# Both convolution groups of a step back to back, in the two halves of the same two PSUM banks

## The chip, the cores and the metric

The kernel runs on all 8 cores of one Trainium2 chip. Each core takes one half (64 rows and one row of margin) of one of four images. The metric is the device time of the slowest core in microseconds (us). Before the change it is 506.71 us, the median of three runs (506.60 to 506.91).

## The reference

For x of shape (4, 128, 128, 512), that is image, channel, row and time, with H = 256:

```python
ms = mean(x * x, axis=channel)
y = x * rsqrt(ms + 1e-6) * g[None, :, None, None]
ab = einsum('oc,bcft->boft', w_in, y) + b_in        # 128 -> 512 channels
a, b = ab[:, :H], ab[:, H:]
y = a * sigmoid(b)
y = depthwise_conv(y, w_dw, 3 x 3, rows centred, time causal) + b_dw
y = silu(y)
out = x + einsum('co,boft->bcft', w_out, y) + b_out  # 256 -> 128 channels
```

## The kernel before, in words

A core handles its 64 output rows as 32 pairs. A "front" m is the pair of input rows that reaches one row further than pair m. All matrix products are done in three passes over a high and a low part of each operand, which gives nearly full float32 accuracy at the rate of the short type: `xn_hi`, `xn_lo` and so on are these parts. ScalarE (ACT) copies out a high part, GpSimd (POOL) subtracts it to get the low part.

The 256 hidden channels are split in two halves of 128, and their depthwise convolution is done in two ways. Half 1 is done on VectorE (DVE): ScalarE writes the first of nine taps into the PSUM tile `p_tap` (`first_tap`), and DVE adds the other eight one after the other (`tap`, L987), the last into `z1`; then ScalarE makes silu of it (`silu_taps`, tile `s`). Half 0 is done on TensorE (PE) as a product with a block matrix: `move_y` turns the gated rows by DMA into the tile `yb`, `block_high` and `block_low` split it, and `conv(u)` (L1233 to L1251) multiplies a group of it. There are 64 such groups, two for each pair. One group is 36 matmuls, of 64 rows each: two tiles of 64 rows work side by side in two banks, so the 36 stand as 18 couples. `silu_block(u)` reads the group's two tiles from PSUM into `zb`, `move_z` turns them back by DMA into the tile `z`, and `z0_high` and `z0_low` split that.

The rest of a step, for front m: `square` and `sum_squares` with `mean_squares` give the mean of squares, which a small DMA gathers (`ms_sb`), POOL raises to the power -1/2 (`inverse_rms`), and two DMAs spread over the partitions (`rinv_b`); POOL multiplies (`normalise`), and `xn_high` and `xn_low` split. `project_b` makes one row of b in a single bank `p_b`, so each must wait for the `tanh` on ScalarE that reads the one before; `half_up` turns tanh into sigmoid. `project_a` makes a in `p_a`, and DVE multiplies it with the sigmoid: `gate0` for half 0, `gate1` (L969) for half 1, which begins a step on DVE. `project_s1` and `project_z0` make the output rows in `p_o` from both halves, and `add_residual` adds x. `z0_high` can write its single buffer only when `project_z0` has finished with the pair before.

All orders are written out by hand, one list for each engine: a head (up to s = 7), a loop over s = 8 to 29 (22 steps, one pair each), and a tail from s = 30. An engine takes its instructions strictly in that order, and so do the DMA queues of SyncE (SP). Semaphores join the lists. In the loop of before, the two groups of a step, `conv(2 * s - 6)` and `conv(2 * s - 5)`, stand apart. Both use the first 256 columns of the two banks of `p_c`; the second 256 columns of the first bank are `p_norm`, where the sum of squares goes. So a group has to wait until `silu_block` has read the one before it. The last groups alternate between `p_c` and `p_a` (`SPARE`).

Eight tap positions in DVE's rolling buffer `y1` are such that in one step of three the middle row's taps have to be done as two instructions each, on DVE and in `first_tap` on ScalarE ("split" below).

Of the kernel before, what the change touches and what calls it, by code (L numbers as in the profile page):

```python
# [12 lines left out]
TILES = 2  # L13
# [6 lines left out]
B_ALT = 14  # L20
PLAIN = 2
# [4 lines left out]
def conv_block(nc, x, params, w_in_t, w_out_t, out):  # L26
# [3 lines left out]
    PAIRS = F // ROWS  # L30
# [5 lines left out]
    TB = T // PH  # L36
# [63 lines left out]
    with ctx:  # L100
# [128 lines left out]
        def _(sp):  # L229
# [138 lines left out]
            for s in range(8, 30):  # L368
                gather_ms(s + 3)
                load(s + 4)  # L370
                move_z(*((s - 3, 0) if s % 2 == 0 else (s - 4, 1)))
                move_z(*((s - 4, 1) if s % 2 == 0 else (s - 3, 0)))
                send_rinv(s + 3)
                store(s - 6, 1)
                store(s - 5, 0)
                spread_rinv(s + 3)
                move_y(s + 1)
            move_z(PAIRS - 5, 0)
            store(PAIRS - 7, 0)
# [22 lines left out]
            store(PAIRS - 2, 1)
# [7 lines left out]
        def _(pool):  # L410
# [112 lines left out]
            for s in range(8, 30):  # L523
                s1_low(s - 5)
                z0_low(s - 5)
                normalise(s + 2)
                inverse_rms(s + 3)
                block_low(s)
                xn_low(s + 2)
            s1_low(PAIRS - 7)  # L530
            z0_low(PAIRS - 7)
            normalise(PAIRS)
            block_low(PAIRS - 2)
            xn_low(PAIRS)
            s1_low(PAIRS - 6)
# [11 lines left out]
        def _(act):  # L547
# [52 lines left out]
            def silu_block(u):  # L600
# [3 lines left out]
                act.wait_ge(blk_ready, u + 1)  # L604
# [172 lines left out]
            for s in range(8, 30):  # L777
                square(s + 3)
                s1_high(s - 5)
                z0_high(s - 5)  # L780
                silu_block(2 * s - 6)
                half_up(s, 1)
                tanh(s + 1, 0, 0)
                mean_squares(s + 3)
                first_tap(s - 2)
                tanh(s + 1, 0, 1)
                silu_taps(s - 3)
                silu_block(2 * s - 5)
                block_high(s)
                xn_high(s + 2)  # L790
                tanh(s + 1, 1, 0)
                half_up(s + 1, 0)
                tanh(s + 1, 1, 1)
            s1_high(PAIRS - 7)
            half_up(PAIRS - 2, 1)
            z0_high(PAIRS - 7)
            silu_block(UNITS_OF_CONV - 10)
            tanh(PAIRS - 1, 0, 0)
            s1_high(PAIRS - 6)
            tanh(PAIRS - 1, 0, 1)  # L800
            first_tap(PAIRS - 4)
            half_up(PAIRS - 1, 0)
            tanh(PAIRS - 1, 1, 0)
            silu_block(UNITS_OF_CONV - 9)
            block_high(PAIRS - 2)
            xn_high(PAIRS)
            tanh(PAIRS - 1, 1, 1)
            silu_taps(PAIRS - 5)
            half_up(PAIRS - 1, 1)
            tanh(PAIRS, 0, 0)  # L810
            z0_high(PAIRS - 6)
            silu_block(UNITS_OF_CONV - 8)
            s1_high(PAIRS - 5)
            tanh(PAIRS, 0, 1)
            first_tap(PAIRS - 3)
            half_up(PAIRS, 0)
            silu_block(UNITS_OF_CONV - 7)
            block_high(PAIRS - 1)
            tanh(PAIRS, 1, 0)
            silu_block(UNITS_OF_CONV - 6)  # L820
            silu_taps(PAIRS - 4)
# [21 lines left out]
        def _(dve):  # L843
# [252 lines left out]
            for s in range(8, 30):  # L1096
# [397 lines left out]
```

## Time and profile before

The profiled execution took 508.1 us; its slowest core, core 6, has a span of 506.3 us from its first to its last instruction, so 1.8 us lie outside the span. The spans of the other cores are 502.3 to 505.1 us.

| what | core 6 |
|---|---|
| PE busy | 475.8 us, 94% |
| DVE busy | 471.5 us, 93% |
| ACT busy | 437.8 us, 86% |
| POOL busy | 413.6 us, 82% |
| DMA, 16 engines | 62.1% of their time |
| POOL, mean of one: normalise L445, inverse rms L437, block_low L460 | 2412, 1676, 2202 ns |
| share of the chain that ended last | PE 79%, DMA 6%, POOL 5%, ACT 4%, DMA issue 2%, DVE 1% |

Busy shares are averages over the whole span. The chain is followed back from the last instruction: at each step to what released it, or, when nothing did, to the instruction ahead of it on its engine. Times such as 213.30 are us from the start of the span. In a row of the timeline, the bracket says how long the engine sat idle and what ended that.

### The profile page before, as it was taken

What the parts mean: (1) busy time and instruction counts of PE and PEld (TensorE: products, weight loads), DVE (VectorE), ACT (ScalarE), POOL (GpSimd) and SP (SyncE); (2) the same over time, 40 slices, a digit from 0 to 9 for tenths busy, and PEclk for the clock granted to TensorE, in tenths of its full rate; (3) what the DMA queues carried; (4) which work ended last, traced back from release to release, by engine and by line L of the source; (5) the groups of instructions that cost most, each with busy time, mean ns of one, the idle gap of its engine ahead of it and who ended that gap; (6) DMA issues with size and microseconds to landing.
All of it is one profiled execution on the core that took longest, in us unless ns stands there. A gap on an engine that the chain in (4) does not pass through costs nothing.

```text
span 506.3 us, 10477 instructions; the slowest of 8 cores (502.3 to 506.3 us)
## 1 busy us (share of the span) xinstructions
PE 475.8 (94%) x3738; PEld 360.5 (71%) x3738; DVE 471.5 (93%) x472; ACT 437.8 (86%) x587; POOL 413.6 (82%) x204
## 2 busy tenths in 40 slices
PE   3876898999999999999999998999999999999886
PEld 3344676777877777777877776778777777778672
DVE  4679998999999999999999998999999999989996
ACT  3488997999999999999999989999999999977741
POOL 2528788879999999999999979999999998975550
PEclk9999999999999999999999999999999999999999
DMA  8255465566578667767787786657667666544445
GB/s 223 75 168 139 125 164 127 170 144 188 172 210 192 180 195 191 173 193 167 193 208 163 191 174 171 192 165 195 166 210 192 192 175 187 138 128 119 96 107 205
DMA packets 66959, 85.61 MB, mean 169 GB/s; under 512 B 16860, under 2 KB 50396, under 8 KB 66908
## 3 DMA queue, kind: packets, MB, share of 16 engines
q1 hardware_dynamic: 66300, 84.31, 62.1%
q10 hardware_dynamic: 608, 0.64, 0.5%
q8 instruction: 30, 0.49, 0.4%
q14 instruction: 21, 0.17, 0.2%
HBM read 33.80 MB, written 16.90 MB: 100 GB/s over the span
## 4 chain that ended last, share of the span: by engine, by line
PE 79%; DMA 6%; POOL 5%; ACT 4%; issue 3%; SPq 2%; DVE 1%; POOLq 0%; ACTq 0%
PE p_c L1248 27%; PE p_b L1166 16%; PE p_a L1166 15%; PE p_o L1292 8%; PE p_o L1277 8%; PE p_c L1179 3%; DMA xr<-x 2%; POOL yb_lo L460 2%; DMA ms_sb<-ms_row 1%; DMA z<-rinv_dram 1%; POOL xn L445 1%; ACT zb L609 1%; ACT sig L573 1%; SPq L295 1%; PE p_tap L1196 1%
## 5 line engine op out<-in xcount | busy, mean ns | idle before, releaser
L987 DVE SCALAR_TENSOR_TENSOR p_tap<-y,par,p_tap 128x1024 f32<-128x1024 f32 (+1 forms) x244 | 290.4, 1198 | 9.5 <-ACT p_tap L620 4.9
L1248 PE MATMUL p_c<-yb_hi,block_lo 64*128 64x256 f32 x744 | 111.8, 295 | 4.0 <-POOL yb_lo L460 4.0
L1248 PE MATMUL p_c<-yb_hi,block_hi 64*128 64x256 f32 x744 | 105.6, 278 | 0.0
L1248 PE MATMUL p_c<-yb_lo,block_hi 64*128 64x256 f32 x744 | 105.5, 278 | 0.0
L573 ACT ACTIVATE sig<-p_b,bin_half 128x512 f32<-128x512 f32 x123 | 84.0, 683 | 11.2 <-PE p_b L1166 9.0
L1248 PEld LDWEIGHTS p_c<-yb_hi,block_lo 64*128 64x128 f32 x744 | 70.8, 185 | 26.6 <-issue 21.0
L460 POOL TENSOR_TENSOR yb_lo<-yb,yb_hi 128x1024 fp32r<-128x1024 f32 x32 | 70.5, 2202 | 16.8 <-ACT yb_hi L589 16.5
L476 POOL TENSOR_TENSOR z_lo<-z,z_hi 128x1024 fp32r<-128x1024 f32 x30 | 72.0, 2398 | 12.4 <-ACT z_hi L657 12.4
L468 POOL TENSOR_TENSOR s_lo<-s,s_hi 128x1024 fp32r<-128x1024 f32 x30 | 72.3, 2409 | 11.8 <-ACT s_hi L640 11.8
L445 POOL TENSOR_TENSOR xn<-xr,rinv_b 128x1024 f32<-128x1024 f32 x29 | 70.0, 2412 | 8.4 <-DMA rinv_b<-rinv_dram 8.0
L581 ACT ACTIVATE sig<-sig,half 128x1024 f32<-128x1024 f32 (+1 forms) x66 | 75.1, 1138 | 0.3
L437 POOL TENSOR_TENSOR rinv<-ms_sb,neg_half 128x8 f32<-128x8 f32 (+1 forms) x33 | 55.3, 1676 | 20.0 <-DMA ms_sb<-ms_row 12.1
L1248 PEld LDWEIGHTS p_c<-yb_lo,block_hi 64*128 64x128 f32 x744 | 71.2, 185 | 0.0
L1248 PEld LDWEIGHTS p_c<-yb_hi,block_hi 64*128 64x128 f32 x744 | 71.1, 185 | 0.0
L452 POOL TENSOR_TENSOR xn_lo<-xn,xn_hi 128x1024 fp32r<-128x1024 f32 x29 | 70.0, 2413 | 1.4 <-ACT xn_hi L563 1.4
L609 ACT ACTIVATE zb<-p_c,par 128x256 f32<-128x256 f32 x124 | 51.5, 467 | 11.0 <-PE p_c L1248 9.9
L1166 PE MATMUL p_b<-xn_hi,win_lo 128*128 128x512 f32 x123 | 51.9, 422 | 6.6 <-ACT sig L573 3.6
L1166 PE MATMUL p_a<-xn_hi,win_lo 128*128 128x512 f32 x130 | 54.0, 415 | 4.0 <-DVE y L954 3.1
L1166 PE MATMUL p_a<-xn_lo,win_hi 128*128 128x512 f32 x130 | 50.9, 392 | 0.0
L1166 PE MATMUL p_a<-xn_hi,win_hi 128*128 128x512 f32 x130 | 50.8, 391 | 0.0
L969 DVE SCALAR_TENSOR_TENSOR y<-p_a,par,sig 128x512 f32<-128x512 f32 x65 | 45.7, 746 | 3.2 <-PE p_a L1166 2.7
L620 ACT ACTIVATE p_tap<-y,par 128x1024 f32<-128x1024 f32 (+1 forms) x42 | 37.7, 913 | 12.6 <-DVE z L987 11.3
(125 smaller groups left out, 932.8 us busy)
## 6 DMA issues: line engine op xcount, KB each, us to landing
yb<-y SPq DMA_DIRECT2D x132, 128.0 KB, 4.3
xr<-x SPq DMA_DIRECT2D x32, 512.0 KB, 5.3
out<-xr SPq DMA_DIRECT2D x64, 256.0 KB, 2.8
rinv_b<-rinv_dram SPq DMA_DIRECT2D x30, 512.0 KB, 5.7
z<-zb SPq DMA_DIRECT2D x240, 64.0 KB, 2.5
y<-zb SPq DMA_DIRECT2D x12, 64.0 KB, 2.3
z<-rinv_dram SPq DMA_DIRECT2D x1, 512.0 KB, 6.5
ms_sb<-ms_row SPq DMA_DIRECT2D x31, 4.0 KB
```

Of the source, the lines that this page charges most:

```text
L437: nc.gpsimd.tensor_tensor(rinv[:, m % 2, begin:], ms_sb[:, m % 2, begin:], neg_half[:, begin:], ALU.pow).then_inc(rinv_ready, 1)
L445: nc.gpsimd.tensor_tensor(xn[:, :], front(m), factor(m), ALU.mult).then_inc(xn_ready, 1)
L452: nc.gpsimd.tensor_tensor(xn_lo[:, m % 2, :], xn[:, :], xn_hi[:, m % 2, :].bitcast(fp32), ALU.subtract).then_inc(xn_lo_ready, 1)
L460: nc.gpsimd.tensor_tensor(yb_lo[:, s, :, 1:1 + TB], yb[:, :, :], yb_hi[:, s, :, 1:1 + TB].bitcast(fp32), ALU.subtract).then_inc(yb_lo_read ...
L468: nc.gpsimd.tensor_tensor(s1_lo[:, m % 2, :, :, :], s1[:, m % 2, :, :, :], s1_hi[:, m % 2, :, :, :].bitcast(fp32), ALU.subtract).then_inc( ...
L476: nc.gpsimd.tensor_tensor(z0_lo[:, :, :], z0[:, m % 2, :, :], z0_hi[:, :, :].bitcast(fp32), ALU.subtract).then_inc(z0_lo_ready, 1)
L573: nc.scalar.activation(sig[:, h, r, :], b_bank(n), ACT.Tanh, bias=bin_half[:, HB + h:HB + h + 1], scale=0.5).then_inc(tanh_ready, 1)
L581: nc.scalar.activation(s, s, ACT.Identity, bias=half[:, 0:1], scale=0.5).then_inc(sig_ready, 1)
L609: nc.scalar.activation(zb[:, 2 * g // G, t, g % (G // 2), :], conv_bank(u, t), ACT.Silu, bias=bblk[:, t * G + g:t * G + g + 1]).then_inc(z ...
L987: last = nc.vector.scalar_tensor_tensor(out=after[:, r:r + n, :], in0=y1[:, at:at + n, kw:kw + T], scalar=wdw[:, kh * KW + kw:kh * KW + kw ...
L1166: ins = nc.tensor.matmul(psum, w, v, start=i == 0, stop=i == len(todo) - 1)
L1248: last = nc.tensor.matmul(conv_bank(u, t), w[rows, g, dp, dj, :], v[rows, (QUAD * k + dp) % BLOCK_SLOTS, g, dj:dj + TB], start=i == 0, sto ...
```

## The change

The constant `MERGED = 8` names the first step in which the two groups of a step are issued one right behind the other. From there on the odd group goes into the second 256 columns of the same two banks. The last two groups, 62 and 63, do the same in the two banks of `p_a`. ScalarE must not read a bank while PE writes it, so `silu_block` of an even group now waits for both groups (`u + 2`), and PE asks only ahead of an even group whether the banks have been read. `sum_squares`, whose result shares a bank with the odd group, waits for one tile more. All other differences are in the five hand-written lists, from s = 8 to the end: the order of the same calls. The head is the same.

```diff
+MERGED = 8
...
-    SPARE = UNITS_OF_CONV - 3
+    FIRST_UNIT = 2 * MERGED - 6
+    SPARE = UNITS_OF_CONV - 2
 
     def conv_bank(u, t):
-        return (p_a if u >= SPARE and u % 2 else p_c)[:, t, 0:TB]
+        at = TB if u >= FIRST_UNIT and u % 2 else 0
+        return (p_a if u >= SPARE else p_c)[:, t, at:at + TB]
+
+    def units_read(m):
+        return 2 * m - 11 if m >= MERGED + 3 else 2 * m - 12
...
             for s in range(8, 30):
+                store(s - 6, 1)
+                move_z(*((s - 3, 0) if s % 2 == 0 else (s - 4, 1)))
                 gather_ms(s + 3)
...
-                act.wait_ge(blk_ready, u + 1)
+                act.wait_ge(blk_ready, u + 2 if u >= FIRST_UNIT and u % 2 == 0 else u + 1)
...
                 tap(s - 2, 3)
+                gate0(s + 1)
                 tap(s - 2, 4)
-                gate0(s + 1)
                 tap(s - 2, 5)
+                tap(s - 2, 6)
                 add_residual(s - 5, 1)
-                tap(s - 2, 6)
                 tap(s - 2, 7)
...
-                    pe.wait_ge(zb_ready, TILES * (2 * m - 12) + 1)
+                    pe.wait_ge(zb_ready, TILES * units_read(m) + 1)
...
-                elif u >= 1:
-                    pe.wait_ge(zb_ready, TILES * (u if u < SPARE else u - 1))
-                if u < SPARE:
+                elif u <= FIRST_UNIT or u % 2 == 0:
+                    if u >= 1:
+                        pe.wait_ge(zb_ready, TILES * u)
                     pe.wait_ge(ms_read, min((u + 11) // 2, FRONTS - 1) - DIRECT + 1)
...
-            for s in range(8, 30):
+            for s in range(MERGED, 30):
+                conv(2 * s - 6)
+                conv(2 * s - 5)
                 project_z0(s - 6, 1)
-                conv(2 * s - 6)
+                project_b(s + 1, 0, 0)
                 project_a(s, 1)
-                project_b(s + 1, 0, 0)
                 sum_squares(s + 3)
+                project_b(s + 1, 0, 1)
                 project_s1(s - 5, 0)
-                project_b(s + 1, 0, 1)
-                conv(2 * s - 5)
                 project_z0(s - 5, 0)
                 project_b(s + 1, 1, 0)
                 project_a(s + 1, 0)
+                project_b(s + 1, 1, 1)
                 project_s1(s - 5, 1)
-                project_b(s + 1, 1, 1)
```

Three lists show it. First PE, at the end of the first group of a step in the loop. `p_c` rows are the group's matmuls (x2: the two tiles side by side), `p_a` rows `project_a`, `p_b` rows `project_b`, `p_o` rows with `z_` `project_z0`. Before:

```order
L1248 MATMUL p_c<-yb_hi,block_lo 128x256 x2
L1248 MATMUL p_c<-yb_hi,block_hi 128x256 x2
L1248 MATMUL p_c<-yb_lo,block_hi 128x256 x2
L1166 MATMUL p_a<-xn_hi,win_lo 128x512
L1166 MATMUL p_a<-xn_hi,win_hi 128x512
L1166 MATMUL p_a<-xn_lo,win_hi 128x512
L1166 MATMUL p_a<-xn_hi,win_lo 128x512
L1166 MATMUL p_a<-xn_hi,win_hi 128x512
L1166 MATMUL p_a<-xn_lo,win_hi 128x512
L1166 MATMUL p_b<-xn_hi,win_lo 128x512
```

Now the end of the step's second group, the 36th row of `p_c` in succession where before there were 18:

```order
L1254 MATMUL p_c<-yb_hi,block_lo 128x256 x2
L1254 MATMUL p_c<-yb_hi,block_hi 128x256 x2
L1254 MATMUL p_c<-yb_lo,block_hi 128x256 x2
L1298 MATMUL p_o<-z_hi,wout_lo 128x512
L1298 MATMUL p_o<-z_hi,wout_hi 128x512
L1298 MATMUL p_o<-z_lo,wout_hi 128x512
L1172 MATMUL p_b<-xn_hi,win_lo 128x512
L1172 MATMUL p_b<-xn_hi,win_hi 128x512
L1172 MATMUL p_b<-xn_lo,win_hi 128x512
L1172 MATMUL p_a<-xn_hi,win_lo 128x512
```

`project_z0` of the pair before and one `project_b` now stand between the groups and `project_a` of half 1, for which `gate1` waits.

Second ACT, most of one step of the loop. `xsq` is `square`, `s_hi` `s1_high`, `z_hi` `z0_high`, `zb` `silu_block`, `sig<-sig` `half_up`, `sig<-p_b` `tanh`, `ms_row` `mean_squares`, `p_tap` `first_tap`, `s<-z` `silu_taps`, `yb_hi` `block_high`. Before:

```order
L554 ACTIVATE xsq<-xr 128x1024
L640 ACTIVATE s_hi<-s 128x1024
L657 ACTIVATE z_hi<-z 128x1024
L609 ACTIVATE zb<-p_c,par 128x256 x2
L581 ACTIVATE sig<-sig,half 128x1024
L573 ACTIVATE sig<-p_b,bin_half 128x512
L597 ACTIVATE ms_row<-p_c,eps 128x256
L620 ACTIVATE p_tap<-y,par 128x1024
L573 ACTIVATE sig<-p_b,bin_half 128x512
L631 ACTIVATE s<-z,par 128x1024
L609 ACTIVATE zb<-p_c,par 128x256 x2
L589 ACTIVATE yb_hi<-yb 128x4x256
```

Now:

```order
L587 ACTIVATE sig<-sig,half 128x1024
L560 ACTIVATE xsq<-xr 128x1024
L615 ACTIVATE zb<-p_c,par 128x256 x2
L663 ACTIVATE z_hi<-z 128x1024
L615 ACTIVATE zb<-p_c,par 128x256 x2
L579 ACTIVATE sig<-p_b,bin_half 128x512
L626 ACTIVATE p_tap<-y,par 128x1024
L595 ACTIVATE yb_hi<-yb 128x4x256
L579 ACTIVATE sig<-p_b,bin_half 128x512
L603 ACTIVATE ms_row<-p_c,eps 128x256
L587 ACTIVATE sig<-sig,half 128x1024
L579 ACTIVATE sig<-p_b,bin_half 128x512
```

Between the first `silu_block` and the second `tanh` there now stand `z0_high`, the second `silu_block`, the first `tanh`, `first_tap` and `block_high`.

Third SP, one step of the loop. `z<-zb` is `move_z`, `yb<-y` `move_y`, `rinv_dram` `send_rinv`, `rinv_b` `spread_rinv`, `out<-xr` a store. Before:

```order
L252 DMA ms_sb<-ms_row 128x1x8
L240 DMA xr<-x 128x1024
L295 DMA z<-zb 64x1x256 x8
L262 DMA rinv_dram<-rinv 128x8
L303 DMA out<-xr 128x512 x2
L271 DMA rinv_b<-rinv_dram 128x1024
L283 DMA yb<-y 32x4x256 x4
```

Now:

```order
L309 DMA out<-xr 128x512
L301 DMA z<-zb 64x1x256 x4
L258 DMA ms_sb<-ms_row 128x1x8
L246 DMA xr<-x 128x1024
L301 DMA z<-zb 64x1x256 x4
L309 DMA out<-xr 128x512
L268 DMA rinv_dram<-rinv 128x8
L289 DMA yb<-y 32x4x256 x4
L277 DMA rinv_b<-rinv_dram 128x1024
```

The four moves of y now stand ahead of the transfer that spreads 1/rms, and one set of four moves of z ahead of the gathering of the mean squares.

## Rows read from the trace of the kernel before

**Rows 1.** Busy time by stretch, core 6, ten steps: stretch, its length, then engines.
```profile
core 6: us, PE busy (x) PEld busy (x) DVE busy (x) ACT busy (x) POOL busy (x), PEclk, DMA share, GB/s
149.69:292.04 142.35, 142.35 (x1163) 110.01 (x1162) 139.57 (x139) 136.48 (x186) 133.41 (x61) 1.00 0.72 186
```

**Rows 2.** Chain of waits that ended last, core 6: start us, us, what.
```profile
203.09 1.36 PE p_a L1166 x6
...
297.79 6.64 DMA ms_sb<-ms_row
```

**Rows 3.** Timeline of DVE, core 1: start us, us, instruction, count.
```profile
128.57 1.40 DVE L969 SCALAR_TENSOR_TENSOR y<-p_a,par,sig 128x512 f32<-128x512 f32 x2
...
442.20 1.41 DVE L969 SCALAR_TENSOR_TENSOR y<-p_a,par,sig 128x512 f32<-128x512 f32 x2
...
484.29 1.28 DVE L987 SCALAR_TENSOR_TENSOR z<-y,par,p_tap 128x1024 f32<-128x1024 f32 x1
...
486.82 1.29 DVE L987 SCALAR_TENSOR_TENSOR p_tap<-y,par,p_tap 128x1024 f32<-128x1024 f32 x1
...
497.15 1.28 DVE L987 SCALAR_TENSOR_TENSOR z<-y,par,p_tap 128x1024 f32<-128x1024 f32 x1
```

**Rows 4.** Timeline of PE, core 6, one group and its neighbours.
```profile
212.97 0.40 PE L1166 MATMUL p_b<-xn_lo,win_hi 128*128 128x512 f32 x1
213.30 0.39 PE L1248 MATMUL p_c<-yb_hi,block_lo 64*128 64x256 f32 x2
213.52 0.28 PE L1248 MATMUL p_c<-yb_hi,block_hi 64*128 64x256 f32 x2
...
215.40 0.28 PE L1248 MATMUL p_c<-yb_lo,block_hi 64*128 64x256 f32 x2
215.61 0.50 PE L1292 MATMUL p_o<-z_hi,wout_lo 128*128 128x512 f32 x1
...
216.41 0.40 PE L1166 MATMUL p_b<-xn_hi,win_lo 128*128 128x512 f32 x1
...
219.18 0.47 PE L1166 MATMUL p_b<-xn_hi,win_lo 128*128 128x512 f32 x1
219.49 0.40 PE L1166 MATMUL p_b<-xn_hi,win_hi 128*128 128x512 f32 x1
```

**Rows 5.** Timeline of ACT, core 6, same step.
```profile
212.76 1.12 ACT L620 ACTIVATE p_tap<-y,par 128x1024 f32<-128x1024 f32 x1 [0.44 <-DVE z L987]
213.82 0.67 ACT L573 ACTIVATE sig<-p_b,bin_half 128x512 f32<-128x512 f32 x1
...
215.72 0.84 ACT L609 ACTIVATE zb<-p_c,par 128x256 f32<-128x256 f32 x2
216.45 1.06 ACT L589 ACTIVATE yb_hi<-yb 128x1024 fp32r<-128x1024 f32 x1
217.40 1.05 ACT L563 ACTIVATE xn_hi<-xn 128x1024 fp32r<-128x1024 f32 x1
218.35 0.69 ACT L573 ACTIVATE sig<-p_b,bin_half 128x512 f32<-128x512 f32 x1
218.92 1.16 ACT L581 ACTIVATE sig<-sig,half 128x1024 f32<-128x1024 f32 x1
```

**Rows 6.** Timeline of PE, core 6, tail: last matmul of `project_z0`.
```profile
438.70 0.39 PE L1292 MATMUL p_o<-z_lo,wout_hi 128*128 128x512 f32 x1
```

**Rows 7.** Timeline of ACT, core 6, tail: `z0_high` behind it; a split `first_tap`.
```profile
439.21 1.06 ACT L657 ACTIVATE z_hi<-z 128x1024 fp32r<-128x1024 f32 x1 [0.64 <-PE p_o L1292]
...
458.01 1.30 ACT L620 ACTIVATE p_tap<-y,par 128x512 f32<-128x512 f32 x2
459.25 1.14 ACT L581 ACTIVATE sig<-sig,half 128x1024 f32<-128x1024 f32 x1
```

**Rows 8.** Timeline of PE, core 1: first matmul of step 8.
```profile
122.20 0.39 PE L1292 MATMUL p_o<-z_hi,wout_lo 128*128 128x512 f32 x1
```

**Rows 9.** Busy time by stretch, core 1, tail from `gate1(30)` to the last tap.
```profile
442.20:497.15 54.95, 50.32 (x435) 39.57 (x435) 52.48 (x52) 35.77 (x50) 30.97 (x14) 1.00 0.47 129
```

**Rows 10.** Tile `rinv_b`, core 6, 130 to 440 us: its 22 transfers.
```profile
DMA to landing us min/median/max: 4.6/5.8/9.2
```

More of the change, by code:

```diff
@@ L401, in _ @@
             store(PAIRS - 2, 0)
+            store(PAIRS - 4, 1)
             store(PAIRS - 2, 1)
@@ L777, in _ @@
             for s in range(8, 30):
+                s1_high(s - 5)
+                half_up(s, 1)
                 square(s + 3)
-                s1_high(s - 5)
+                silu_block(2 * s - 6)
                 z0_high(s - 5)
-                silu_block(2 * s - 6)
-                half_up(s, 1)
+                silu_block(2 * s - 5)
                 tanh(s + 1, 0, 0)
+                first_tap(s - 2)
+                block_high(s)
+                tanh(s + 1, 0, 1)
                 mean_squares(s + 3)
-                first_tap(s - 2)
@@ L786, in _ @@
-                tanh(s + 1, 0, 1)
+                half_up(s + 1, 0)
+                tanh(s + 1, 1, 0)
                 silu_taps(s - 3)
-                silu_block(2 * s - 5)
-                block_high(s)
+                tanh(s + 1, 1, 1)
                 xn_high(s + 2)
[L791 to L794, printed above, removed]
             half_up(PAIRS - 2, 1)
             z0_high(PAIRS - 7)
+            s1_high(PAIRS - 7)
@@ L797, in _ @@
+            s1_high(PAIRS - 6)
             silu_block(UNITS_OF_CONV - 10)
             tanh(PAIRS - 1, 0, 0)
-            s1_high(PAIRS - 6)
+            first_tap(PAIRS - 4)
+            silu_block(UNITS_OF_CONV - 9)
             tanh(PAIRS - 1, 0, 1)
-            first_tap(PAIRS - 4)
+            block_high(PAIRS - 2)
+            tanh(PAIRS - 1, 1, 0)
+            tanh(PAIRS - 1, 1, 1)
             half_up(PAIRS - 1, 0)
-            tanh(PAIRS - 1, 1, 0)
-            silu_block(UNITS_OF_CONV - 9)
@@ L805, in _ @@
-            block_high(PAIRS - 2)
             xn_high(PAIRS)
-            tanh(PAIRS - 1, 1, 1)
             silu_taps(PAIRS - 5)
             half_up(PAIRS - 1, 1)
+            z0_high(PAIRS - 6)
+            first_tap(PAIRS - 3)
+            s1_high(PAIRS - 5)
+            block_high(PAIRS - 1)
             tanh(PAIRS, 0, 0)
-            z0_high(PAIRS - 6)
             silu_block(UNITS_OF_CONV - 8)
-            s1_high(PAIRS - 5)
             tanh(PAIRS, 0, 1)
-            first_tap(PAIRS - 3)
@@ L816, in _ @@
             half_up(PAIRS, 0)
+            silu_taps(PAIRS - 4)
+            tanh(PAIRS, 1, 0)
             silu_block(UNITS_OF_CONV - 7)
[L818 to L821, printed above, removed]
             z0_high(PAIRS - 5)
-            silu_block(UNITS_OF_CONV - 5)
             tanh(PAIRS, 1, 1)
             half_up(PAIRS, 1)
+            s1_high(PAIRS - 4)
+            first_tap(PAIRS - 2)
             block_high(PAIRS)
-            first_tap(PAIRS - 2)
@@ L1424, in _ @@
             project_z0(PAIRS - 5, 0)
-            project_a(PAIRS, 1)
             project_s1(PAIRS - 5, 1)
+            project_z0(PAIRS - 5, 1)
             conv(UNITS_OF_CONV - 4)
-            project_z0(PAIRS - 5, 1)
             conv(UNITS_OF_CONV - 3)
             conv(UNITS_OF_CONV - 2)
+            conv(UNITS_OF_CONV - 1)
             project_s1(PAIRS - 4, 0)
```

94 lines of the change are left out of this document (46 added, 48 removed).

## The prediction, made before the changed kernel ran

> **What bounds the kernel now.** I read the busy times by stretch first. In ten steps of the loop PE is busy for all of 142.35 us, DVE for 139.57, ACT for 136.48 and POOL for 133.41 [rows 1]. PE sets the pace, but the next engine is only 2% behind. The chain of waits says the same: through the loop it is PE after PE, with one break, a gathering transfer that took 6.64 us to land and held core 6 back for about 2 us [rows 2]. Then I took the length of a step from the start of `gate1` on core 1, which has no such break: (442.20 - 128.57) / 22 = 14.26 us a step [rows 3]. Last, the timeline of PE shows what a step spends on changing between the 64-row matmuls of a group and the 128-row matmuls around it.
>
> **What the change removes.** A couple of a group's matmuls follows the one before it after (215.40 - 213.52) / 16 = 0.1175 us; a 128-row matmul of 512 columns follows after 1.36 / 6 = 0.23 [rows 2, 4]. Going into a group, the steps are 0.33 (212.97 to 213.30) and 0.22 (213.30 to 213.52), so 0.10 + 0.10 too much. Coming out they are 0.21 (215.40 to 215.61) and then 0.80 for three where 0.69 is the rule, so 0.09 + 0.11 too much [rows 4]. A group costs 0.40 us in such changes. Two groups in one piece pay it once: 0.40 us less PE work in each of 22 steps, 8.8 us in all.
>
> By the Trainium skill a change of tiling mode drains TensorE (TensorEngine Tiling (Array Packing), Key Properties); taken alone, this rule would give the whole 8.8 us back, 497.9 us. The rows agree with the drain, and the next part shows why I don't count it as gained.
>
> **What comes late next: a loop through ACT and PE.** `p_b` is one bank, so the third `project_b` of a step waits for the second `tanh`. In ACT's new list that `tanh` stands behind `silu_block` of the even group (which now waits for both groups), `z0_high`, the other `silu_block`, the first `tanh`, `first_tap` and `block_high`. Behind that `project_b` PE has only a fixed list up to the next groups. I walk round once, in us from the first matmul of the pair of groups:
>
> - Pair of groups: 0.22 and then 34 couples at 0.1175 = 4.22 to its last couple.
> - The `silu_block` could begin 0.32 later (215.40 to 215.72) and takes 0.73 [rows 4, 5]: 5.27. But `z0_high` also needs `project_z0` of the pair before, now right behind the groups: 0.21 to its first matmul, 0.80 - 0.23 = 0.57 to its last, and 0.51 from there to `z0_high` (438.70 to 439.21) [rows 6, 7]: 4.22 + 1.29 = 5.51.
> - ACT then has no gap: `z0_high` 0.95 (as the same form in 216.45 to 217.40), `silu_block` 0.73, `tanh` 0.57, `first_tap` 1.06 (212.76 to 213.82), `block_high` 0.95 [rows 5]. The second `tanh` starts at 9.77.
> - From the start of a `tanh` to the `project_b` that waited for it: 0.83 (218.35 to 219.18) [rows 4, 5]: 10.60. Without the wait PE would be there at about 10.2 (4.22, 0.21, 0.80, nine matmuls and three more at 0.23 = 2.76, the sum of squares with its two changes about 0.8, six at 0.23 = 1.4).
> - PE to the next pair: 0.31 for the first matmul after a wait (219.18 to 219.49), two at 0.23, twelve at 0.23, and 0.10 for going into the group: 3.63 [rows 4]. Sum 14.23.
>
> In a split step `first_tap` takes 1.24 (458.01 to 459.25) instead of 1.06 [rows 7]; 7 of the 22 steps are split. Mean: 14.23 + 7 x 0.18 / 22 = 14.29 us, against 14.26 before. So PE's 0.40 us turn into a wait in front of one `project_b`. 22 steps take 314.3 us instead of 313.6: +0.7. Every hand-over is uncertain by about 0.05, so the loop by 1.1 us either way. DVE needs at least 139.57 / 10 = 13.96 busy a step [rows 1], a little more with its hand-overs and split steps; it stays just below this loop, so its reordered list changes nothing.
>
> **Entering the loop.** The head is the same until PE reaches step 8 at 122.20 on core 1 [rows 8]. The groups go in there about 0.10 later, and `gate1(8)` must wait for `project_a`, now behind the whole pair: 4.22 + 0.21 + 0.80 + 0.69 + five matmuls at 0.23, 1.15, + 0.43 for the hand-over (matmul start to reader; the bounds are the 0.32 and 0.51 above) = 7.50. So `gate1(8)` is at 129.8 instead of 128.57 [rows 3]: +1.2. Since loop and phase are counted from there, `gate1(30)` comes 0.7 + 1.2 = 1.9 us later.
>
> **The tail.** From `gate1(30)` to the last tap core 1 takes 54.95 us, of which DVE is busy 52.48 [rows 9]. About 0.8 of the rest is what DVE always loses between dependent taps; 1.7 are waits for a projection, a first tap or an output row. In the new lists the groups come earlier and in pairs and the residual adds later, so I expect these 1.7 to go. One new wait comes: between the last tap of pair 30 and the next tap stood two residual adds, and this took 2.53 us (484.29 to 486.82) [rows 3], which is what the `first_tap` between them needs; now one add stands there, 1.20 + 0.66, so about 0.7 is waited. Net -1.0, with bounds of -1.7 (all waits gone) and +1.5 (a projection for DVE late once more by as much as these 1.7, with the 0.7 on top, less what the earlier groups give).
>
> **Other edits at nothing:** the wait of `sum_squares` for one tile more is met at 5.51 + 0.95 + 0.5 = 7.0, and PE is there at 7.4; if that cover went, its 0.4 would be swallowed by the wait at 10.2. The separate stores and POOL's new order lie beside PE; POOL is busy 13.3 of 14.3 us.
>
> **Sum.** +1.9 - 1.0 = +0.9. The profiled execution has 508.1 us, of which 1.8 lie outside the span of core 6. That span has the delayed transfer, 2 us; cores 0 and 1 (505.1 us) have none and stand for the usual run, as 505.1 + 1.8 = 506.9 is near the median 506.7. By that core: 505.1 + 0.9 + 1.8 = 507.8, less the 0.2 by which the median is lower: 507.6. Bounds of the sum: 507.6 - 1.1 - 0.7 = 505.8 and 507.6 + 1.1 + 2.5 = 511.2. I take 507.4, a little below, as one of the hand-overs was read from the tail only.
>
> **Rivals.**
> 1. Faster: the loop above is shorter than I add up (a hand-over that is in part hidden, `z0_high` not waiting), and DVE sets the pace. For it: DVE's 13.96 is 0.3 below PE today and the sum has nine terms; against it: every term is a start-to-start time. A step would be about 14.08 (13.96 and 0.12 for split steps), 0.18 less than before, so -4.0 over 22 steps; with +1.2 and -1.0 the time is 506.7 - 3.8 = 502.9. The Trainium skill's rule leads to the same time (Perfetto Trace Analysis, Identifying the Most-Contended Engine: optimise the engine of highest occupancy first): by it the 0.40 would count until the next engine is full.
> 2. Slower: 1/rms comes late. `spread_rinv` now stands behind four moves of y. In the same clock `inverse_rms` ends at about 16.0, the sending takes 0.5, the four moves 2.5, so the spreading goes out at 19.2, and lands 5.8 later in the median, 9.2 at most [rows 10]: 25.0 to 28.4. POOL wants it when `block_low` is done, at 12.1 + 14.3 = 26.4. It decides from a landing time of 7.2. Were the transfer typically 0.2 us over what POOL's and ACT's slack take up, the loop is 0.2 longer: +4.4, so 511.8. For it: ACT and POOL have only about 0.5 us slack a step. Against it: the median leaves 1.4.
> 3. The change doesn't do what it says: the changes of mode stay, because a wait falls between the two groups. The list shows 36 rows in succession and no wait ahead of the odd group but one long met; then the step is 0.2 longer, 511.
>
> **Chances.** The loop as added up 0.56; rival 1 0.22; rival 2 0.17; rival 3 0.05. About 0.2% (1.0 us) is what a measurement of this kernel can tell from no change, so "the same" is 505.7 to 507.7. Of the first case 0.05 fall below, 0.34 inside, 0.17 above; with rival 1 below, rival 2 above and rival 3 split: faster 0.27, same 0.36, slower 0.37. The forecast's own range is 505.8 to 509.5; over all cases 503.0 to 511.0, which leaves about 2 in 10 outside.
>
> **What would show it.** Right: a step of 14.2 to 14.4 us in the loop, PE no longer busy throughout but idle or slowed about 0.4 us a step before the third `project_b`, released by ACT; two couples at 0.22 fewer per step; `gate1(8)` 1.2 us later; the waits of DVE in the tail gone except one for `first_tap`. Rival 1 is right if a step is near 14.08, DVE has no waits and PE waits for DVE. Rival 2 is right if POOL's `xn` waits for `rinv_b` in most steps. The prediction is wrong in its main step if the wait for `tanh` is absent though the step isn't shorter.

## The result, and the profile after

The changed kernel takes 510.97 us (median of 4 executions, 509.96 to 511.05) against 506.65 us of the kernel before, measured beside it (4 executions, 505.64 to 506.91). The ratio is 1.0087, 95% interval 1.0074 to 1.0100: it is slower by 4.3 us. The forecast was 507.4 us with a range of its own of 505.8 to 509.5, which the measured time is above; "slower by over 0.2%" had a chance of 0.37 there. All means and ratios below leave out executions in which the cores of a die ran over 1% longer at a lower granted clock.

The profiled execution took 511.05 us; its slowest core is core 3 with a span of 509.2 us, and the others have 504.9 to 507.6 us. The page of that core, its busy times, the granted clock in 40 slices, and the engines of the chain of waits:

```profile
PE 472.9 (93%) x3738; PEld 363.3 (71%) x3738; DVE 472.1 (93%) x472; ACT 437.2 (86%) x587; POOL 413.8 (81%) x204
...
PEclk9999799999999999999999999999999999999988
...
PE 59%; ACT 15%; issue 12%; DMA 3%; DVE 3%; POOL 3%; SPq 2%; POOLq 0%; ACTq 0%
```

PE is busy 2.9 us less than before (core 3 against core 6) and the chain lies on PE for 59% instead of 79%; ACT has gone from 4% to 15%. PE no longer sets the pace alone. Ten steps of the loop on core 3 (columns as in [rows 1]), and the waits of the loop, 130 to 440 us (us in total, times, longest):

```profile
150.38:293.52 143.14, 139.83 (x1160) 110.05 (x1160) 139.75 (x139) 135.73 (x185) 132.62 (x61) 1.00 0.62 184
```

```profile
PEld p_b L1172 <- issue: 26.0, 43, 1.7
...
PE p_b L1172 <- ACT sig L579: 7.6, 23, 1.3
...
DVE p_tap L993 <- ACT p_tap L626: 1.7, 7, 0.5
ACT p_tap L626 <- DVE z L993: 0.9, 1, 0.9
```

In [rows 1] PE was busy for all of 142.35 us. Now ten steps take 143.14 us, of which PE is idle 3.3; the idle time ends once a step with the `tanh` (`sig`) in front of a `project_b` (`p_b`), 7.6 us in the whole loop or 0.35 a step. DVE waits 1.7 us in the whole loop.

The cores don't enter the loop at the same time, so I compare stretches and not spans. Core 3 had the same head in both kernels (`gate0(8)` at 121.59 and 121.55 us), which makes its stretches the books of the change. The last column has all eight cores at the entry, the six in each kernel whose loop had no single step lengthened by something else, as a late transfer, and the tails in which the clock did not fall:

| stretch, core 3 | before | after | difference | forecast | all cores, before and after |
|---|---|---|---|---|---|
| to `gate1(8)` | 127.14 | 129.47 | +2.33 | +1.2 | `gate0(8)` to `gate1(8)` 5.56, 7.88 to 7.93 |
| 22 steps | 313.70 | 315.37 | +1.67 | +0.7 | 14.25 to 14.26 a step, 14.33 to 14.34 |
| tail | 63.99 | 64.41 | +0.42 | -1.0 | 62.9, 62.4, where the clock did not fall |
| sum | 504.83 | 509.25 | +4.42 | +0.9 | |

### The profile page after: what moved, and what is told of

It reads as the page before. It is cut to its first block, busy times and chain, and to the rows that moved or that the text cites. A ratio compares the mean times of both kernels' runs of the same rounds, so it can differ in the third digit from the quotient of the medians.

```text
span 509.2 us, 10450 instructions; the slowest of 8 cores (504.9 to 509.2 us)
## 1 busy us (share of the span) xinstructions
PE 472.9 (93%) x3738; PEld 363.3 (71%) x3738; DVE 472.1 (93%) x472; ACT 437.2 (86%) x587; POOL 413.8 (81%) x204
## 4 chain that ended last, share of the span: by engine, by line
PE 59%; ACT 15%; issue 12%; DMA 3%; DVE 3%; POOL 3%; SPq 2%; POOLq 0%; ACTq 0%
PE p_c L1254 26%; PE p_b L1172 10%; PE p_a L1172 9%; PE p_o L1298 6%; ACT p_tap L626 5%; ACT sig L579 5%; PE p_o L1283 4%; ACT zb L615 4%; DMA xr<-x 1%; DVE p_tap L993 1%; DMA z<-rinv_dram 1%; SPq L301 1%; POOL xn L451 1%; SPq L289 1%; POOL yb_lo L466 1%
## 5 line engine op out<-in xcount | busy, mean ns | idle before, releaser
L1254 PE MATMUL p_c<-yb_hi,block_lo 64*128 64x256 f32 x744 | 110.4, 290 | 0.8 <-POOL yb_lo L466 0.6
L1254 PE MATMUL p_c<-yb_hi,block_hi 64*128 64x256 f32 x744 | 106.7, 280 | 0.0
L1254 PEld LDWEIGHTS p_c<-yb_hi,block_lo 64*128 64x128 f32 x744 | 72.0, 187 | 14.7 <-issue 13.4
L1254 PEld LDWEIGHTS p_c<-yb_lo,block_hi 64*128 64x128 f32 x744 | 72.3, 188 | 0.0
L1254 PEld LDWEIGHTS p_c<-yb_hi,block_hi 64*128 64x128 f32 x744 | 72.2, 188 | 0.0
L1172 PE MATMUL p_b<-xn_hi,win_lo 128*128 128x512 f32 x123 | 53.8, 437 | 13.2 <-ACT sig L579 10.2
L1172 PE MATMUL p_a<-xn_hi,win_lo 128*128 128x512 f32 x130 | 52.0, 400 | 5.7 <-DVE y L960 4.7
L1172 PEld LDWEIGHTS p_b<-xn_hi,win_lo 128*128 128x128 f32 x123 | 23.1, 187 | 42.3 <-issue 35.1
```

The source lines that it names most:

```text
L1172: ins = nc.tensor.matmul(psum, w, v, start=i == 0, stop=i == len(todo) - 1)
L1254: last = nc.tensor.matmul(conv_bank(u, t), w[rows, g, dp, dj, :], v[rows, (QUAD * k + dp) % BLOCK_SLOTS, g, dj:dj + TB], start=i == 0, sto ...
```

## Experiments

Each kernel was timed beside the kernel before, on the same chip. "Mean core" is the mean span over all cores and timed executions, which moves less by chance than the slowest core; "two falls" is the share of the cores whose granted clock over the span was under 0.9955. One fall to the lower level leaves 0.996 to 0.997, so these cores had two or more, as a rule one in the head and one in the tail. The kernels ran on three chips; the kernel before had a mean core of 503.8 to 503.9 us on each.

| kernel | ratio, interval | us | mean core | two falls | step | `gate0(8)` to `gate1(8)` | tail without a fall |
|---|---|---|---|---|---|---|---|
| before | 1 | 507 | 503.8 | 0.18 to 0.27 | 14.25 | 5.56 | 62.9 |
| after | 1.0087, 1.0074 to 1.0100 | 510.97 | 506.8 | 0.31 | 14.33 | 7.91 | 62.4 |
| loop_only | 1.0075, 1.0047 to 1.0103 | 511.68 | 507.7 | 0.21 | 14.32 | 7.91 | 62.7 |
| tail_only | 1.0036, 1.0016 to 1.0056 | 509.21 | 505.5 | 0.60 | 14.29 | 5.56 | 62.3 |
| z0_ahead | 0.9994, 0.9973 to 1.0015 | 507.29 | 503.2 | 0.31 | 14.13 | 6.82 | 62.3 |
| half_z_high | 1.0028, 1.0003 to 1.0052 | 508.24 | 504.2 | 0.34 | 14.14 | 7.90 | 62.3 |
| tail_filled | 1.0094, 1.0074 to 1.0114 | 511.63 | 507.1 | 0 | 14.33 | 7.91 | 62.4 |
| entry_z0 | 1.0093, 1.0078 to 1.0108 | 511.66 | 507.5 | 0.28 | 14.35 | 6.83 | 62.4 |
| z0_ahead_old_tail | 1.0009, 0.9988 to 1.0031 | 508.15 | 503.1 | 0.17 | 14.13 | 6.83 | 62.65 |
| half_z_high_before | 1.0002, 0.9988 to 1.0016 | 507.04 | 503.7 | 0.17 | 14.25 | 5.56 | 62.9 |
| z0_ahead_filled | 0.9978, 0.9962 to 0.9994 | 506.31 | 502.3 | 0.06 | 14.15 | 6.82 | 62.35 |
| before_filled | 0.9988, 0.9972 to 1.0004 | 506.61 | 503.4 | 0.01 | 14.25 | 5.56 | 62.93 |
| sums_early | 1.0246, 1.0223 to 1.0270 | 519.80 | 516.5 | 0 | 14.76 | 8.15 | 62.4 |

The step is a 22nd of the loop on the least disturbed cores of the profiled execution. In the kernels with the shorter step these are few, 1 to 3 of 8, as most cores had some steps longer by 0.3 us or more. The mean of all eight cores is 14.28 before, 14.34 after, 14.26 in `half_z_high_before`, 14.21 in `half_z_high`, 14.18 in `z0_ahead`, 14.19 with the old tail and 14.21 in `z0_ahead_filled`. In some of the longer steps a transfer came late (POOL waited up to 1.9 us for `rinv_b` on core 7 of `z0_ahead`); for the others the cause is not shown.

**Which part costs.** `loop_only` has the new lists for steps 8 to 29 and the old ones behind, `tail_only` the reverse.

> The changed loop (s = 8 to 29, groups 10 to 53 in pairs) with the tail of the kernel before. Theory A (two thirds of the loss are the loop and its entry, one third is the tail with its slow clock): a step of 14.33 us, gate1(8) 1.2 to 1.6 us later, the tail again 62.9 us on a core without a slow clock; total 506.7 + 1.7 + 1.3 = 509.7 us. Rival B (the loss is made in the tail, where the clock falls on more cores): 507.5 us or less.

> The loop of the kernel before with the changed tail (groups 54 to 63 in pairs). Theory A: steps of 14.26 us as before, the tail about 62.4 us on a core whose clock stays up and 63.5 to 64.5 where it falls, total 507.0 to 508.0. Rival B: 509 us or more. If the slow clock in the tail is only chance and not made by the new order, 506.2.

The loop and its entry alone are as slow as the whole change, 2 us slower than expected; 1 us of that is the entry, which took 2.3 us more and not 1.2 to 1.6. The tail alone also costs 0.4%. That is more than its theory said (507.0 to 508.0), and its time is the one that the rival named (509 or more), though its 62.3 us without a fall of the clock are less than before. Two things make the cost. The pair of groups that now opens the tail delays `gate1(30)`: it waits 0.77 us for `project_a` on core 2, whose clock didn't fall, and the last step of the loop takes 14.95 to 14.99 us on every core instead of 14.1, which the tail's 0.6 us doesn't make up for. In the table this hides in the step of 14.29. And 7 of the 8 cores of its profiled execution fell to the lower clock, some twice, and had tails of 63.2 to 65.5 us.

**The loop through ACT and PE.** `half_z_high` leaves out half of the copy `z0_high` for the pairs 3 to 24; `half_z_high_before` does the same to the kernel before. `z0_ahead` takes `z0_high` off the way instead:

```diff
+                project_z0(s - 6, 1)
                 conv(2 * s - 6)
                 conv(2 * s - 5)
-                project_z0(s - 6, 1)
...
-                silu_block(2 * s - 6)
                 z0_high(s - 5)
+                silu_block(2 * s - 6)
                 silu_block(2 * s - 5)
```

> The changed kernel, but z0_high copies only half of its columns for pairs 3 to 24, so its time falls from 0.97 to about 0.54 us; the order stays (the rest of the high part is left over from an earlier pair, so the output is not the reference's). Theory A: ACT's chain behind the pair of groups is 0.43 shorter, the step falls to DVE's 14.1, total about 506.5. Rival C: the step stays at 14.33.

> The kernel before, with z0_high copying only half of its columns for the pairs 3 to 24 (the other half of the copy is left out), as was done to the changed kernel in half_z_high, where it took the step from 14.33 to 14.14-14.2. Theory (in the kernel before VectorE's work and the wait ahead of gate1 set the step and ScalarE's copy lies beside them; the copy stands in the loop through TensorE and ScalarE only behind a pair of groups): steps of 14.2 to 14.25 and a time within 0.2% of the kernel before. Rival (ScalarE's order set the step in both kernels, and any shorter copy there helps as much): steps 0.1 us or more shorter than 14.25, and 2 to 3 us off the time.

> The changed kernel, in the loop with project_z0(s-6,1) ahead of the pair of groups again and z0_high ahead of both silu_block. Theory A (the loop through z0_high, first_tap and block_high to the second tanh sets the step): that loop is 0.5 us shorter, so another one decides, DVE at 14.08 or ACT's whole list; a step of 14.1 to 14.2 us, the wait ahead of the third project_b gone, total 506 to 508. Rival C (the step of 14.33 comes from something else, as the two halves sharing their banks or the order on DVE): 14.33 and 511 as before.

The two half copies are the cleanest pair. The same work left out shortens the new step by up to 0.19 us and the old one by nothing (313.5 to 313.7 us for 22 steps on every core, as before): ACT is in the loop that sets the pace only behind a pair of groups. `gate1(8)` and `gate1(30)`, 22 steps apart, on core 7 of `half_z_high` (its shortest loop, 311.06 us) and on core 0 of `half_z_high_before` (313.63 us):

```profile
128.76 1.41 DVE L976 SCALAR_TENSOR_TENSOR y<-p_a,par,sig 128x512 f32<-128x512 f32 x2
...
439.82 1.41 DVE L976 SCALAR_TENSOR_TENSOR y<-p_a,par,sig 128x512 f32<-128x512 f32 x2
```

```profile
128.28 1.41 DVE L970 SCALAR_TENSOR_TENSOR y<-p_a,par,sig 128x512 f32<-128x512 f32 x2
...
441.91 1.41 DVE L970 SCALAR_TENSOR_TENSOR y<-p_a,par,sig 128x512 f32<-128x512 f32 x2
```

The time of `half_z_high`, 508.24 us, is 1.7 above what was expected of it: its entry still costs 2.3 us, and most cores had longer steps. With `z0_ahead` the undisturbed step is 14.13 us. The same ten steps of its core 0, and all that DVE waits in them:

```profile
148.32:289.78 141.46, 139.86 (x1161) 110.20 (x1160) 139.16 (x139) 136.06 (x185) 132.70 (x61) 1.00 0.63 187
```

```profile
DVE y L975 <- PE p_a L1172: 0.5, 3, 0.2
```

DVE now sets the pace: it waits 0.5 us in 141. This is the state of rival 1, whose step was put at 14.08. It took a shorter way through ACT to get there. The edit moves two things at once, `project_z0` and `z0_high`, and takes 1.1 us off the entry too; what each is worth alone was not measured. Its time is that of the kernel before.

**The entry.** In `entry_z0` step 8 alone has its `project_z0(2,1)` ahead of the pair:

```diff
+                if s == MERGED:
+                    project_z0(s - 6, 1)
                 conv(2 * s - 6)
                 conv(2 * s - 5)
-                project_z0(s - 6, 1)
+                if s > MERGED:
+                    project_z0(s - 6, 1)
```

> The changed kernel with one step in the old order of one piece: in step 8 alone project_z0(2,1) stands ahead of the pair of groups, from step 9 behind it. Theory (the entry costs 2.35 us because the head's add_residual(2,1) waits for that projection behind the whole pair): DVE's wait of 2.26 ahead of that residual is gone, gate0(8) to gate1(8) takes 6.8 us and not 7.91 (before 5.56), and the next steps are as in the changed kernel (14.2, then the longer first pair-to-pair step, in all up to 0.3 different); spans 1.0 to 1.3 us shorter. Rival (the pair of groups itself, whose end the silu, the tanh and with them gate1(8) wait for, sets the entry, and the residual's wait lies beside it): 7.9 us as before and no gain.

Timeline of DVE, core 3 of the kernel before, then core 3 of the changed kernel, then core 5 of `entry_z0`; the `xr` row is `add_residual(2,1)`, the 1.4 us row `gate1(8)`:

```profile
123.97 0.75 DVE L1000 SCALAR_TENSOR_TENSOR xr<-p_o,par,xr 128x512 f32<-128x512 f32 x1
...
127.14 1.40 DVE L969 SCALAR_TENSOR_TENSOR y<-p_a,par,sig 128x512 f32<-128x512 f32 x2
```

```profile
121.55 1.28 DVE L960 SCALAR_TENSOR_TENSOR y<-p_a,par,sig 128x1024 f32<-128x1024 f32 x1
122.74 1.28 DVE L993 SCALAR_TENSOR_TENSOR p_tap<-y,par,p_tap 128x1024 f32<-128x1024 f32 x1
126.29 0.75 DVE L1006 SCALAR_TENSOR_TENSOR xr<-p_o,par,xr 128x512 f32<-128x512 f32 x1 [2.27 <-PE p_o L1298]
126.96 1.28 DVE L993 SCALAR_TENSOR_TENSOR p_tap<-y,par,p_tap 128x1024 f32<-128x1024 f32 x1
128.28 1.28 DVE L993 SCALAR_TENSOR_TENSOR z<-y,par,p_tap 128x1024 f32<-128x1024 f32 x1
129.47 1.41 DVE L975 SCALAR_TENSOR_TENSOR y<-p_a,par,sig 128x512 f32<-128x512 f32 x2
```

```profile
123.26 0.75 DVE L1006 SCALAR_TENSOR_TENSOR xr<-p_o,par,xr 128x512 f32<-128x512 f32 x1
123.92 1.28 DVE L993 SCALAR_TENSOR_TENSOR p_tap<-y,par,p_tap 128x1024 f32<-128x1024 f32 x1
125.23 1.28 DVE L993 SCALAR_TENSOR_TENSOR z<-y,par,p_tap 128x1024 f32<-128x1024 f32 x1
127.70 1.42 DVE L975 SCALAR_TENSOR_TENSOR y<-p_a,par,sig 128x512 f32<-128x512 f32 x2 [1.18 <-PE p_a L1172]
```

In the changed kernel the residual waits 2.27 us for a projection that now stands behind 36 couples, and two taps and `gate1(8)` queue behind it. Without that wait DVE waits 1.18 us at `gate1(8)` itself, for `project_a`. So 1.1 us of the 2.33 belong to the residual and 1.2 to the pair. But the projection's 0.69 us on PE, now ahead of the pair, come back: the next step takes 14.72 to 14.83 us on seven of eight cores instead of 14.17 to 14.21. Net 0.55 us are won instead of the 1.0 to 1.3 that were expected of the spans, too little to be seen in the time, which did not move; the mean core did not get shorter either (507.5 against 506.8 us).

**The clock in the tail.** `tail_filled` is the changed kernel with ten matmuls more, in two places of the tail where PE stood still:

```diff
             project_z0(PAIRS - 4, 1)
+            fill(5)
             project_s1(PAIRS - 3, 0)
+            fill(5)
             project_z0(PAIRS - 3, 0)
```

> The changed kernel with ten matmuls more (128x512, inputs that never change, into the first bank of p_c, which nobody reads then): five right ahead of the first three-matmul group of project_s1(29,0) and five right ahead of project_z0(29,0), the two places of the tail where TensorE stood still for 1.79 and 1.74 us. Theory (the standstill itself makes the granted clock fall, and the low clock costs 0.9 to 2.1 us of the tail on 5 of 8 cores): no core falls to 1.2 GHz near 493, and every core's tail is 62.3 to 62.6 us; loop and entry as in the changed kernel (steps 14.33, gate0(8) to gate1(8) 7.9 us), so spans 1 to 2 us shorter on the cores that fell, and a median about 1 us under the changed kernel's 510.97. Rival (the fall has nothing to do with the standstill, but comes with the load before it): the clock falls as often as before, tails of 63.2 to 64.4 on about half of the cores, and no gain.

Timeline of PE in that stretch, core 3: first the changed kernel, then `tail_filled`.

```profile
489.81 0.40 PE L1298 MATMUL p_b<-z_lo,wout_hi 128*128 128x512 f32 x1
491.60 0.47 PE L1283 MATMUL p_o<-s_hi,wout_lo 128*128 128x512 f32 x1 [1.39 <-DVE xr L1006]
491.91 0.39 PE L1283 MATMUL p_o<-s_hi,wout_hi 128*128 128x512 f32 x1
492.14 0.40 PE L1283 MATMUL p_o<-s_lo,wout_hi 128*128 128x512 f32 x1
493.88 0.80 PE L1298 MATMUL p_o<-z_hi,wout_lo 128*128 128x512 f32 x1 [1.34 <-POOL z_lo L482]
494.47 0.63 PE L1298 MATMUL p_o<-z_hi,wout_hi 128*128 128x512 f32 x1
494.90 0.63 PE L1298 MATMUL p_o<-z_lo,wout_hi 128*128 128x512 f32 x1
```

```profile
491.22 1.31 PE L1305 MATMUL p_c<-win_hi,wout_hi 128*128 128x512 f32 x5
492.77 0.47 PE L1283 MATMUL p_o<-s_hi,wout_lo 128*128 128x512 f32 x1 [0.24 <-DVE xr L1006]
...
493.54 1.31 PE L1305 MATMUL p_c<-win_hi,wout_hi 128*128 128x512 f32 x5
495.09 0.50 PE L1298 MATMUL p_o<-z_hi,wout_lo 128*128 128x512 f32 x1 [0.23 <-POOL z_lo L482]
495.43 0.40 PE L1298 MATMUL p_o<-z_hi,wout_hi 128*128 128x512 f32 x1
495.67 0.39 PE L1298 MATMUL p_o<-z_lo,wout_hi 128*128 128x512 f32 x1
```

After two idle times with three matmuls between them the matmuls of the changed kernel follow one another after 0.43 us instead of 0.23: the granted clock is 0.50 from 494 to 499 us, the 1.2 GHz level, and the tail 64.41 us. A fall near these gaps was seen on four cores (not five, as the expectation counts). With the gaps filled no core fell in the tail, and all eight tails are 62.3 to 62.6 us. The Trainium skill tells of a kernel in which PE idles shortly between groups of matmuls so often that its clock goes down and up (TensorE: Matmul & The Clock Gate, A second HAM failure mode: psum-queue depth-cycling). These traces agree on the four cores that fell; on the other four the clock held through gaps as long. But the time did not follow: 511.63 us, where 1 us less was expected. The slowest core of that profiled execution, core 3, entered the loop late (`gate0(8)` at 122.00 us) and had one long step of 15.02 us, and the fall of the clock is shown as a cost of single cores, not of the changed kernel's median.

**Both repairs together.**

> The changed kernel's loop with project_z0(s-6,1) ahead of the pair and z0_high(s-5) ahead of both silu_block, and behind the loop the tail of the kernel before. Theory (loop of 14.13 to 14.20 us a step, entry 6.8 us, and the old tail, which costs 0.4 us more on undisturbed cores but lets the clock fall less often): cleanest spans about 500.8, most cores under 503, the median 505 to 507, so 0.998 to 1.000 of before and a little faster than with the new tail (507.3). Rival (the low clock comes with the loop's denser load of TensorE, whatever the tail): tails of 63.6 and above on half of the cores, and 507 to 508.

> Both edits that took away a cost of the changed kernel, in one: project_z0(s-6,1) ahead of the pair and z0_high(s-5) ahead of both silu_block in the loop, and the ten matmuls in the two gaps of TensorE in the tail. Theory: loop of 14.13 to 14.2 us a step, where VectorE has no idle time left, entry 6.8 us, tail 62.3 to 62.4 us on every core; the mean over cores and runs, 503.2 with z0_ahead alone, falls by 0.3 (0.9 us on the third of the cores whose clock fell) to 502.9, and the time, which the slowest core gives, to 506.5 to 507.3, so 0.998 to 1.000 of before. Rival (what is left of the slowest core is late transfers, and the tail's clock adds nothing to the cores that these delay): the mean falls but the time stays at 507.3.

> The kernel before with seven matmuls more (128x512, constant inputs, into the first bank of p_c) in the tail, between project_s1(29,0) and project_z0(29,0), where TensorE stood still for 2.1 us and the granted clock fell on about a quarter of the cores. Theory (standing still makes the clock fall, in this kernel too): no core at 1.2 GHz between 485 and 500, every tail 62.9; the mean over cores and runs 0.2 to 0.3 under the 503.85 of before, the time 0 to 0.5 us less, so 0.999 to 1.000. Rival (the fall in this kernel has another cause than that gap): the share of cores with a mean clock under 0.9955 stays near 0.25.

`z0_ahead_filled` is faster than the kernel before by 0.22%, and the interval leaves out 1, if narrowly. Its mean core is 0.9 us under that of `z0_ahead`, which was more than expected (0.3); they ran on different chips, so only part of it is surely the clock's. The changed tail is in it with its gaps filled, so all its eight tails are 62.3 to 62.4 us. `before_filled` has two falls on 1% of the cores instead of 18% on the same chip, none of them in the tail in its profiled execution, a mean core 0.4 us lower, and a time that can't be told from before. With the old tail `z0_ahead` gains nothing measurable either (508.15 us, 505 to 507 expected), though only one core of its profiled execution fell in the tail.

**One move more.** In `sums_early` the sum of squares goes ahead of `project_a` in the loop:

```diff
                 project_b(s + 1, 0, 0)
-                project_a(s, 1)
                 sum_squares(s + 3)
+                project_a(s, 1)
```

> z0_ahead_filled with one more move in the loop: sum_squares(s+3) ahead of project_a(s,1) and not behind it, so that what starts the way over the 1/rms to rinv_b starts some 1.3 us earlier on TensorE. Theory (the slowest core is set by steps in which POOL's xn waits for rinv_b, 1 to 2 us each, and this gives that transfer room): the steps of 14.8 to 15.4 grow fewer, the slowest core comes nearer the mean (2.6 us above it with z0_ahead, 1.7 before), and the time is 506 to 507. Rival (ScalarE's mean_squares stands behind tanh(s+1,0,1) anyway, and takes the sum no earlier): nothing moves but TensorE's order, and project_a(s,1) 0.5 us later costs VectorE's gate1 up to that much: 14.2 to 14.6 a step, 507.5 to 515.

The rival's way, but beyond its range of 507.5 to 515 us. The sum needs 0.57 us ahead of `project_a`, and PE first waits 0.51 us for `silu_block` (`zb`) of the odd group, whose first tile lies where the sum goes. The rival did not have this wait. So `project_a` starts about 1.1 us later; DVE, which had no idle time left, waits 0.74 us a step for it, and the step is 0.61 us longer than in `z0_ahead_filled`, 13.4 us in 22 steps. PE of core 0 in one step, and DVE's waits in ten:

```profile
170.35 0.64 PE L1185 MATMUL p_c<-xsq,ones 128*32 128x256 f32 x8 [0.51 <-ACT zb L615]
170.92 0.50 PE L1172 MATMUL p_a<-xn_hi,win_lo 128*128 128x512 f32 x1
```

```profile
DVE y L975 <- PE p_a L1172: 7.4, 10, 1.0
```

## Why the prediction was wrong, step by step

- **The mode changes (0.40 us per group less): right, and used as forecast.** 36 couples stand in succession, the last one 4.22 us after the first. In [rows 4] 2.64 us pass from the matmul ahead of a group to the one behind it. For the pair these are 4.78 (207.48 to 212.26 below), 0.50 less than twice 2.64; one slow follower (0.11) less, and one ordinary 0.23 more, as the matmuls that stood between the groups now follow others, make it 0.38. PE has become idle instead of the step shorter.
- **The loop through ACT and PE: right in every term that binds, a little too small in the mean.** ACT and PE of core 3 in the step whose pair starts at 207.81 (`zb` is `silu_block`, `sig<-p_b` a `tanh`):

```profile
213.34 1.06 ACT L663 ACTIVATE z_hi<-z 128x1024 fp32r<-128x1024 f32 x1
214.30 0.82 ACT L615 ACTIVATE zb<-p_c,par 128x256 f32<-128x256 f32 x2
...
216.63 1.07 ACT L595 ACTIVATE yb_hi<-yb 128x1024 fp32r<-128x1024 f32 x1
217.58 0.69 ACT L579 ACTIVATE sig<-p_b,bin_half 128x512 f32<-128x512 f32 x1
```

```profile
207.48 0.40 PE L1283 MATMUL p_o<-s_lo,wout_hi 128*128 128x512 f32 x1
207.81 0.39 PE L1254 MATMUL p_c<-yb_hi,block_lo 64*128 64x256 f32 x2
...
212.03 0.29 PE L1254 MATMUL p_c<-yb_lo,block_hi 64*128 64x256 f32 x2
212.26 0.50 PE L1298 MATMUL p_o<-z_hi,wout_lo 128*128 128x512 f32 x1
...
218.41 0.47 PE L1172 MATMUL p_b<-xn_hi,win_lo 128*128 128x512 f32 x1 [0.24 <-ACT sig L579]
...
222.05 0.38 PE L1254 MATMUL p_c<-yb_hi,block_lo 64*128 64x256 f32 x2
```

From 207.81: last couple at 4.22, `z0_high` at 5.53, second `tanh` at 9.77, third `project_b` at 10.60, next pair at 14.24. The forecast said 4.22, 5.51, 9.77, 10.60 and 14.23. What the sum did not have is that every other pair takes 4.30 us to its last couple instead of 4.24, and that one step is 14.69, in which `z0_high` came at 5.80. So the mean was 14.335 and not 14.29, which is the missing 1.0 us of 22 steps; it is inside the 1.1 us that stood beside the sum. PE's own list was put 0.15 us too short: without the wait it would have been at the third `project_b` at 10.36 (10.60 less 0.24 idle) and not at 10.2, which changed nothing, as the wait ends later.
- **The entry: the step that failed.** The forecast took for granted that nothing but `gate1(8)` needs what the pair delays, and priced that rightly (+1.2; 1.27 in `entry_z0`, 6.83 less 5.56). What DVE has to do ahead of `gate1(8)` stood in the sum at nothing. But the head's list of DVE holds `add_residual(2,1)` two taps ahead of `gate1(8)`, and the projection it reads is the first thing that the new loop puts behind the pair. That made +2.33. `entry_z0` shows that 0.55 of the 1.1 too much is a real loss, and that the rest would be PE's own time elsewhere.
- **The tail: the second step that failed. -1.0 was met up to the last tap, in part by luck, and what lies behind it was left out.** On core 1 [rows 9] became

```profile
442.52:496.40 53.88, 46.98 (x398) 36.76 (x397) 52.18 (x51) 35.39 (x49) 32.09 (x14) 1.00 0.44 117
```

that is -1.07. Of this only 0.77 is idle time of DVE (2.47 before, 1.70 now); 0.30 is less busy time, which the forecast did not have. The wait for `first_tap` is there as forecast (0.59 us, 0.7 forecast), but not all others are gone: 0.39 us stay for an output row and 0.2 for a projection. And DVE's last wait, for the last projection (`p_c`), grew from 1.16 to 1.68 us, which gives back half; -0.5 stays. DVE of core 1, the last wait before, then three waits after:

```profile
500.92 1.61 DVE L1000 SCALAR_TENSOR_TENSOR xr<-p_c,par,xr 128x512 f32<-128x512 f32 x2 [1.16 <-PE p_c L1271]
```

```profile
484.54 3.94 DVE L993 SCALAR_TENSOR_TENSOR p_tap<-y,par,p_tap 128x1024 f32<-128x1024 f32 x3 [0.59 <-ACT p_tap L626]
...
492.57 0.75 DVE L1006 SCALAR_TENSOR_TENSOR xr<-p_o,par,xr 128x512 f32<-128x512 f32 x1 [0.39 <-PE p_o L1298]
...
500.68 1.61 DVE L1006 SCALAR_TENSOR_TENSOR xr<-p_c,par,xr 128x512 f32<-128x512 f32 x2 [1.68 <-PE p_c L1277]
```

The new order also makes two gaps on PE near the end, in which the clock of 4 of 8 cores fell (2 of 8 before), +0.9 us on three of them and +2.0 on core 3. The forecast's bounds looked at DVE's waits alone.
- **Rival 1 (DVE sets the pace)** was false here and true once ACT's way was shortened. **Rival 2 (late 1/rms)** was false as a steady wait: POOL's `xn` waited 0.8 us for it in the whole execution on core 3, and the transfer landed after 4.9 us in the median there (5.8 on core 6 in [rows 10]). **Rival 3** was false: the pair runs through without a wait, 4.22 us to its last couple. That both rivals named about the measured time (511.8 and 511) is chance.
- **The time.** 507.4 missed by 3.6 us. On core 3 of the profiled execution, 1.1 of this lies in the entry, 1.0 in the loop, and 1.4 in the tail, all in one direction. 511.0 is above the forecast's own range (505.8 to 509.5), whose bounds held nothing for the entry, and at the upper end of the range over all cases. How much of the median's miss is the tail's stays open, as `tail_filled`, whose tails are 62.3 to 62.6 us on every core, was no faster.

## What to carry to other kernels

When the work of the busiest engine is shortened by grouping, walk the loop through the other engines once from start to start: it gave the new step within 0.05 us, and it names what to move (`z0_high` and its projection). Moved, they turned a kernel slower by 0.9% into one as fast as before (0.9994); with the gaps in the tail filled as well it was faster by 0.2%, at the edge of what was measured. Do the same for the first step that has the new order: the queue of the old order behind it may hold an instruction that needs what was moved back. And look at every end of a stage for gaps of the matrix engine: filling them with idle matmuls kept its clock up in the tail here and lengthened no tail, though what it alone gains in time could not be told from none in any kernel.

## What was not expected of the hardware

- The granted clock fell to 0.5 after PE had stood still twice (from 489.81 to 491.60 and from 492.14 to 493.88 us, start to start, with three matmuls between), on 4 of 8 cores and not on the other four, whose gaps are as long (1.78 and 1.75 us on core 1). In the kernel before the clock fell at one gap of 2.1 us on 2 of 8. In `tail_only` 7 of 8 cores fell. Why some cores fall and others with the same order don't stays open.
- A pair of groups took 4.24 and 4.30 us to its last couple in turn, with the same instructions; what makes the 0.06 us wasn't found.
